# An axial-attention block with eight sequences as its softmax unit, and PSUM banks shared among the stages

### What does this kernel compute?

```python
def _mha(x, qw, qb, kw, kb, vw, vb, pw, pb, rel):          # x: 8 x 128 x 56 x 56
    q, k, v = (_conv1x1(w, b, x) split into NH=4 heads of HD=128, per row)
    att = einsum('bhndi,bhndj->bhnij', q, k) * HD ** -0.5
    att = softmax(att + bias[None, None], axis=-1)
    out = einsum('bhnij,bhndj->bhnid', att, v)
    return _conv1x1(pw, pb, out) + x

ax, ay = split(x, 2, axis=1)
ax = _mha(ax, ...)
ay = _mha(ay.transpose(0, 1, 3, 2), ...).transpose(0, 1, 3, 2)
net = _conv1x1(cp_w, cp_b, concatenate([ax, ay], axis=1)) * ls1 + x
h = gelu(_conv1x1(m1_w, m1_b, net))
out = _conv1x1(m2_w, m2_b, h) * ls2 + net
```

### What does the change do?

The unit of the attention is now a step of eight sequences (a block); a phase has two steps instead of four quads. The scores of a step fill two banks, and the DVE operations of the softmax and the exponential work on 896 columns at once. The two banks of the scores are also those of the query products, so a query waits for the bias addition (`added`) or for ACT's copy of the query two before it. Four query products follow each other in a step. There are four banks of weighed inputs, two of which take the projections also, and the banks of the transposed probabilities are those of the MLP. `u` has one buffer instead of two, and `below` is gone: the subtraction is done in place in `score`. The MLP's stages are placed anew: both contractions of the last block and the compression in the even step, the expansions in the odd one. The number and shapes of the matmuls are unchanged.

```diff
-        u = sb("u", [P, 2, ROWS, NH, L])
-        score = sb("score", [QR, QW])
-        below = sb("below", [QR, QW])
+        u = sb("u", [P, ROWS, NH, L])
+        score = sb("score", [QR, 2, QW])
...
-        ps_score = bank("ps_score")
-        ps_pt = bank("ps_pt")
-        ps_z = [bank("ps_z0"), bank("ps_z1")]
-        ps_un = [bank("ps_un0"), bank("ps_un1")]
+        ps_s = ctx.enter_context(nc.psum_tensor("ps_s", [P, 2, 512], F32))
+        ps_un = [ps_s[:, 0], ps_s[:, 1]]
+        ps_z = [bank(f"ps_z{n}") for n in range(4)]
+        ps_o = ps_z[0:2]
         ps_mlp = [bank("ps_mlp0"), bank("ps_mlp1")]
+        ps_pt = ps_mlp
...
@@ tensor @@
+            def query(q, hs, br, h):
+                s = 2 * q + hs
                 pe.wait_ge(xhi_made[hs], q + 1)
+                pe.wait_ge(xlo_made, s + 1)
+                if known(s):
+                    if h < 2:
+                        pe.wait_ge(added, s)
+                    else:
+                        pe.wait_ge(u_out, 4 * s + h - 1)
...
+                three(ps_un[h % 2][:, 0:BLK], u_hi[:, br, h], u_lo[:, br, h], x_hi[:, hs, :], x_lo[:, hs, :],
                       True, True).then_inc(u_done, 1)
...
             def phase(q, cur, prev, later, c=None, buf=0):
+                s = 2 * q
+                scores(s + 1, 1)
+                if c is not None and known(c):
+                    pe.wait_ge(hid_made, 4 * c)
+                probs_t(s)
+                if later is not None:
+                    for h in range(NH):
+                        query(q + 1, 0, later[0], h)
+                if c is not None and known(c):
+                    probs_read(s)
+                    contract(c - 1, 0)
+                    contract(c - 1, 1)
+                if prev is not None:
+                    project(s, prev[0], 0, 1 - buf)
+                    project(s, prev[0], 1, 1 - buf)
+                if c is not None:
+                    if not known(c):
+                        probs_read(s)
+                    compress(c)
+                weigh(s, 0)
+
+                s = 2 * q + 1
+                if later is not None:
+                    scores(s + 1, 0)
+                if c is not None:
+                    pe.wait_ge(net_made, 2 * c + 2)
+                probs_t(s)
+                if later is not None:
+                    for h in range(NH):
+                        query(q + 1, 1, later[0], h)
+                if c is not None:
+                    probs_read(s)
+                    expand(c, (0, 1))
+                if prev is not None:
+                    project(s, prev[0], 2, 1 - buf)
+                    project(s, prev[0], 3, 1 - buf)
+                if c is not None:
+                    expand(c, (2, 3))
+                weigh(s, 1)
...
@@ scalar @@
             def phase(q, cur, prev, later, after, c=None, buf=0):
+                s = 2 * q
+                probs_hi(s)
+                if later is not None:
+                    for h in range(NH):
+                        query_out(s + 2, h, later[0])
+                exps(s + 1)
+                if c is not None:
+                    split_cpin(c, 0, hid, mo)
+                    split_cpin(c, 1, hid, mo)
+                rows_hi(q, 0)
+                rows_hi(q, 1)
+                if prev is not None:
+                    project_out(s, 0, *prev)
+                    project_out(s, 1, *prev)
+                z_out(s, 0, buf)
+
+                s = 2 * q + 1
+                probs_hi(s)
+                if later is not None:
+                    for h in range(NH):
+                        query_out(s + 2, h, later[0])
+                if after:
+                    columns_hi(q + 2, 0)
+                if later is not None:
+                    exps(s + 1)
+                if c is not None:
+                    nc.scalar.activation(warm[:, :], cols[:, 0:1], ACT.Gelu)
+                    hidden(c, 0, ps_mlp[0])
+                    hidden(c, 1, ps_mlp[1])
+                if prev is not None:
+                    project_out(s, 2, *prev)
+                    project_out(s, 3, *prev)
+                if c is not None:
+                    hidden(c, 2, ps_mlp[0])
+                    hidden(c, 3, ps_mlp[1])
+                    if later is not None:
                         nc.scalar.activation(warm[:, :], cols[:, 0:1], ACT.Exp)
+                z_out(s, 1, buf)
...
@@ vector @@
             def phase(q, cur, later, c=None, buf=0):
+                s = 2 * q
+                if known(q):
+                    weighed_lo(s - 1, 1, 1 - buf, 0)
+                softmax_a(s + 1, cur[0])
+                probs_lo(s)
+                if known(q):
+                    weighed_lo(s - 1, 1, 1 - buf, 1)
+                softmax_s(s + 1)
+                if c is not None:
+                    split_cpin_y(c, hid, mo[:, 0:2], mo[:, 2:4])
+                if later is not None:
+                    columns_hi(q + 1, 1)
+                if c is not None and known(c):
+                    add_out(c - 1, 0, nets[0], ps_mlp)
+                softmax_b(s + 1)
+                if c is not None:
+                    if known(c):
+                        add_out(c - 1, 1, nets[0], ps_mlp)
+                    add_net(c, nets[0], ps_mlp, 16 * c + 16, mo[:, 0:2])
+
+                s = 2 * q + 1
+                weighed_lo(s - 1, 0, buf, 0)
+                if later is not None:
+                    softmax_a(s + 1, later[0])
+                probs_lo(s)
+                weighed_lo(s - 1, 0, buf, 1)
+                if later is not None:
+                    softmax_s(s + 1)
+                    softmax_b(s + 1)
+                if c is not None:
+                    hidden_hi(c, 0, 2)
+                    hidden_lo(c)
...
+                    add_input_y(then, hid if later is not None else cpin_late)
+                if c is not None:
+                    hidden_hi(c, 2, 1)
+                    hidden_hi(c, 3, 1)
```

More of the change, by code:

```diff
@@ L223, in tail_arrived, with projected @@
             return x_tail
+        def projected(c):
+            if isinstance(c, int) and c >= FIRST:
+                return 8 * (PHASES - 2 + (c - FIRST) // 2) + 4
+            return 8 * (c + LAG) - 4
         def known(v, least=1):
@@ L304, in _, with rows, columns_of, phase @@
             load_tail(0)
[L306 to L318, removed]
+            def rows(q, hs, br, blk):
+                sp.wait_ge(xthi_made, 2 * q + hs + 1)
+                sp.wait_ge(xtlo_made, 2 * q + hs + 1)
+                load_rows(hs, br, blk)
+            def columns_of(s, hs, br, blk):
+                sp.wait_ge(xlo_made, s + 1)
+                sp.wait_ge(s_done, s + 1)
+                load_columns(hs, br, blk)
+            def phase(q, later, after, c=None):
                 if later:
-                    rows(0)
-                    cols_of(0)
+                    columns_of(2 * q + 1, 1, later[0], 2 * later[1] + 1)
+                    for hs in range(2):
+                        rows(q, hs, later[0], 2 * later[1] + hs)
                 if c is not None and known(c):
                     store(c - 1, nets[0])
-                if later:
-                    rows(1)
                 if c is not None:
@@ L329, in phase @@
                     load_tail(c + 1)
[L330 to L341, removed]
+                if after:
+                    columns_of(2 * q + 2, 0, after[0], 2 * after[1])
+            columns_of(0, 0, attended(1)[0], 2 * attended(1)[1])
+            for q in range(7):
+                phase(q, attended(q + 1), attended(q + 2), q - LAG if q >= LAG else None)
+            with sp.Fori(0, 22) as i:
+                phase(2 * i + 7, (1, i + 5), (0, i + 3), 2 * i + 1)
+                phase(2 * i + 8, (0, i + 3), (1, i + 6), 2 * i + 2)
+            for q in range(51, PHASES):
+                phase(q, attended(q + 1) if q + 1 < PHASES else None, attended(q + 2) if q + 2 < PHASES else None,
+                      q - LAG)
+            sp.wait_ge(s_done, STEPS)
             load_tail(FIRST + 1, xs, late_in)
@@ L409, in probs_t @@
[L409 to L440, removed]
@@ L442, in query, with scores @@
[L442 to L452 removed]
+            def scores(s, hs):
+                pe.wait_ge(u_out, 4 * s + 4)
+                for kk in range(2):
+                    for pair in range(2):
+                        for hp in range(2):
+                            for sq in range(2):
+                                n = 4 * kk + 2 * sq + pair
+                                at = ((kk * 2 + pair) * 2 + sq) * L
+                                for h in range(2):
+                                    last = mm(ps_s[PAD * h:PAD * h + L, hp, at:at + L], u[:, n, 2 * hp + h, :],
+                                              xs[:, hs, n * L:(n + 1) * L], start=True, stop=True)
+                last.then_inc(s_done, 1)
@@ new lines, in probs_t @@
+            def probs_t(s):
+                pe.wait_ge(prob_made, s + 1)
+                for kk in range(2):
```

(126 more changed lines are left out.)

402 lines of the change are left out of this document (149 added, 253 removed).

### Where does the old version spend its time?

The page is one execution under the profiler, slowest core; times in us unless marked ns, Lnnn a source line. Parts: engine busy times, 40 slices in busy tenths (PEclk is TensorE's granted clock), DMA queues, the critical chain, the costliest instruction groups (busy, mean ns, idle before and its releaser), DMA issues.

```text
span 1865.4 us, 54544 instructions
## 1 busy us (share of the span) xinstructions
PE 1822.5 (98%) x18208; PEld 1657.8 (89%) x18208; DVE 1674.8 (90%) x2783; ACT 1283.1 (69%) x2508; POOL 691.2 (37%) x568
## 2 busy tenths in 40 slices
PE   7888999999999999999999999999999999999998
PEld 5677999999999999999999999999999999999877
DVE  6889999999999999999999999999999999999865
ACT  4767777777776777777777767776777777777631
POOL 1422433433333333333333333333333333333343
PEclk9999999999999999999999999999999999999999
DMA  4111112121211111111212121111111121212111
GB/s 131 41 31 41 61 51 69 49 69 49 69 44 59 54 59 59 59 59 49 69 49 69 49 67 43 62 55 59 59 59 59 49 69 49 69 46 67 38 60 50
DMA packets 54275, 107.26 MB, mean 58 GB/s; under 512 B 7632, under 2 KB 27088, under 8 KB 54224
## 3 DMA queue, kind: packets, MB, share of 16 engines
q1 hardware_dynamic: 54080, 106.56, 18.1%
q10 hardware_dynamic: 144, 0.02, 0.0%
HBM read 80.86 MB, written 25.69 MB: 57 GB/s over the span
## 4 chain that ended last, share of the span: by engine, by line
PE 92%; DVE 3%; issue 2%; DMA 1%; POOL 1%; ACT 1%; SPq 0%; DVEq 0%; ACTq 0%
PE ps_score L405 11%; PE ps_mlp L366 11%; PE ps_mlp L364 11%; PE ps_mlp L365 11%; PE ps_z L437 10%; PE ps_un L364 10%; PE ps_un L366 10%; PE ps_un L365 10%; PE ps_pt L416 6%; DVE z_lo L854 1%; DVE score L811 1%; DVE row_max L816 1%; PE ps_z L364 0%; DVE hid_hi L905 0%; ACT u L634 0%
## 5 line engine op out<-in xcount | busy, mean ns | idle before, releaser
L1032 POOL TENSOR_TENSOR xt_lo<-xt,xt_hi 128x512 fp32r<-128x512 f32 x112 | 144.1, 1287 | 439.9 <-ACT xt_hi L646 439.9
L634 ACT ACTIVATE u<-ps_un,u_bias 128x448 f32<-128x448 f32 x448 | 266.6, 634 | 27.6 <-PE ps_un L366 22.5
L854 DVE TENSOR_TENSOR z_lo<-ps_z,z_hi 128x448 fp32r<-128x448 f32 x448 | 256.9, 615 | 0.2 <-ACT z_hi L666 0.2
L364 PE MATMUL ps_un<-z_hi,o_lo 128*128 128x224 f32 x896 | 245.6, 274 | 9.6 <-DVE z_lo L854 7.9
L666 ACT ACTIVATE z_hi<-ps_z 128x448 fp32r<-128x448 f32 x448 | 220.5, 544 | 37.9 <-PE ps_z L437 33.9
L365 PE MATMUL ps_un<-z_lo,o_hi 128*128 128x224 f32 x896 | 245.9, 274 | 0.0
L366 PE MATMUL ps_un<-z_hi,o_hi 128*128 128x224 f32 x896 | 245.7, 274 | 0.0
L839 DVE TENSOR_TENSOR prob<-expd,row_rec 120x448 f32<-120x448 f32 x224 | 237.6, 1061 | 7.7
L1027 POOL TENSOR_TENSOR x_lo<-xs,x_hi 128x448 fp32r<-128x448 f32 x112 | 144.3, 1288 | 268.5 <-DVE x_hi L805 235.5
L405 PE MATMUL ps_score<-xs,u 128*56 128x56 f32 x7168 | 233.6, 218 | 0.3 <-issue 0.3
L405 PEld LDWEIGHTS ps_score<-xs,u 128*56 128x56 f32 x7168 | 204.4, 132 | 26.0 <-issue 0.7
(11 more groups left out here) (152 smaller groups left out, 4932.7 us busy)
## 6 DMA issues: line engine op xcount, KB each, us to landing
xs<-xseq SPq DMA_DIRECT2D x112, 224.0 KB, 2.7
xt<-xtok SPq DMA_DIRECT2D x224, 112.0 KB
x_tail<-xtail SPq DMA_DIRECT2D x53, 448.0 KB, 3.3
out<-net SPq DMA_DIRECT2D x53, 448.0 KB, 2.5
xs<-xtail SPq DMA_DIRECT2D x3, 448.0 KB, 3.9
out<-u SPq DMA_DIRECT2D x3, 448.0 KB, 2.7
ay<-wq SPq DMA_DIRECT2D x2, 256.0 KB, 4.1
ay<-wk SPq DMA_DIRECT2D x2, 256.0 KB, 5.0
```

The lines of the kernel that those rows point to most:

```text
L364: mm(ps, w_lo, a_hi, start=first, stop=False)
L634: nc.scalar.activation(u[:, hs, :, h, :], ps_un[bk][:, 0:BLK].rearrange("p (s i) -> p s i", i=L), ACT.Identity, bias=u_bias[:, br, h:h + 1 ...
L854: nc.vector.tensor_tensor(weighed(z_lo, buf, k, sq), weighed_ps(sq), weighed(z_hi, buf, k, sq).bitcast(F32), ALU.subtract).then_inc(made, 1)
```

### How fast was the old version?

| | value |
|---|---|
| median of 3 runs | 1866.67 us (1864.14 to 1870.12) |
| the profiled execution's own time | 1867.22 us |
| its span | 1865.4 us |
| mean granted TensorE clock, of full speed | 0.997 |
| PE busy | 1822.5 us, 98% |
| PEld busy | 1657.8 us, 89% |
| DVE busy | 1674.8 us, 90% |
| ACT busy | 1283.1 us, 69% |
| POOL busy | 691.2 us, 37% |
| chain of waits: PE's share | 92% |
| chain of waits: DVE's share | 3% |

### Faster or slower?

Change in run time: +10.5%.

The kernel after took 2061.55 us (median of 4 runs, 2056.61 to 2069.72) against 1866.07 us before (median of 4): 1.105 times as long, with a 95% interval of 1.1016 to 1.1084. That is 195 us more.

The account below looks back on a forecast made before the run. The prediction took PE to bound the kernel; stands of 1.6 + 0.7 + 1.0 less 0.6 for joins made 2.7 us a phase, 140 us over some 52 phases, or 2007 us. It predicted 2000 us, between 1890 and 2090.

Parts of the forecast that it names:

- PE bounds: Whole kernel: PE shows no idle time between 230 and 1000 us, so a 32 us phase is the sum of its instructions.
- DVE's saved time: Softmax on DVE: one 896-column operation about 1.1 us, against 0.62 us for each of 448; the saving is off the path.
- The joins: Between groups of matmuls on PE: half of the joins go, on the path, saving an estimated 0.6 us a phase.
- The first query: After each step's transposes on PE: stands about 0.5 us, plus 0.5 to 0.9 us in one step of two; 1.6 in the sum.
- The mechanism of the score banks: At the first query: DVE's 1.1 us addition starts 0.2 us after the transposes, which cover only 0.8 us; stand about 0.5 us.
- the table load: On ACT in one step of two, before copying weighed inputs: delays DVE and so the first query another 0.5 to 0.9 us.
- The third query: Four queries over two banks go at ACT's copying pace, so the third stands 0.3 us; 0.7 us in the phase sum.
- the second output addition: Before the compression, even step: DVE reaches it about 14.5 us in, PE about 12.5; PE stands up to 2 us, half counted.
- The sum: Per phase: 1.6 + 0.7 + 1.0 less 0.6, or 2.7 us; over some 52 phases 140 us, giving 2007 us.
- The way to the other side: DVE, with some 10% less work, runs ahead; joins outweigh short query stands: 1845 us; chance 0.12 for faster by over 0.3%.

### Why was the prediction right in its direction, and what it missed?

The main cause of the measured outcome: with the larger unit and the shared banks, PE comes to stand 4.4 us in each phase of 32 us behind work of DVE, ACT and SyncE, where it had shown no idle time. Three waits make nearly all of it: queries that go into the banks of the scores and so wait for the bias addition, the compression behind an output addition that DVE makes after the softmax's multiplication, and a residual addition that waits for a store which SyncE issues after four row loads. With these three undone (the queries moved to banks of weighed inputs, the output addition ahead of the softmax's sum, the store ahead of the row loads), and all else of the change kept, the kernel took 1887.5 us, against 2061.6 with them and 1866 before.

- **PE bounds, the matmuls stay, DVE's saved time is worth nothing.** Right: DVE is busy 197 us less and the kernel takes 195 us more. But DVE's time came to count in the kernel after, because PE waits for it at fixed places: with the wide softmax operations split in halves again, the kernel took 2151.7 us.
- **The joins save about 0.6 us a phase.** It fits: 0.5 us in the kernel after and 0.6 in the one with the three waits undone, both as what is left when the stands are taken off the phase. The joins themselves were not measured.
- **The first query stands 0.5 us in each step, and in one step of two 0.5 to 0.9 us more, for ACT's table load.** The mechanism of the score banks was right, and so was the table load, which was put too high; the odd step had a wait that the prediction lacked. The stands were 0.9 us in the even step, which is the one behind the table load, and 1.5 us in the odd one. With the store put ahead of the row loads, and nothing else, they were 0.9 and 0.55 us: the odd step then stands what was forecast, the even one 0.35 us more, and there DVE stands idle 1.3 us for ACT's copy, which starts right after the table load. The other 0.95 us of the odd step were the store, which held the residual addition ahead of the bias addition. With it undone the kernel took 2010.0 us, 51.6 us less. The prediction traced the bank's readers but never asked what else the operations ahead of the bias addition wait for, SyncE's queue among them.
- **The third query stands 0.3 us.** Right, 0.3 us twice a phase.
- **DVE reaches the second output addition about 14.5 us into the even step and PE stands up to 2 us, half of which overlaps the other stands.** It stood 1.4 us in the kernel after, and all of it counts in the phase. The order on DVE was read rightly, but DVE starts that addition 12.7 us into the even step, not 14.5, while PE arrives at 12.2. One reason is the multiplication: it took 1.44 us and not 2. The 1.09 us for 448 columns that were doubled are a mean of operations of 0.62 us and of others of 0.83 and 1.44 us, which ran beside POOL. That what PE gains earlier is lost there was seen in a run: with the queries moved off the score banks its idle time at the compression grew from 1.25 to 1.57 us. But with the addition moved ahead of the softmax's sum the kernel took 2057.0 us, 4.6 less only. The waits stand in one loop: with one gone, the store still held the next residual addition, so that by the phases with a whole clock 0.8 of the 1.4 us were won; and behind the longer stand at the next query the clock fell in 22 of 49 phases, 1.5 us each, which took nearly all of the rest (some 33 us, an estimate).
- **The sum, 2.7 us a phase, 2007 us, or about 2000.** Measured 3.85 us a phase and 2061.6 us. By terms: 2.4 us at the first queries instead of 1.6, 0.6 at the third queries instead of 0.7, 1.4 at the compression instead of 1.0, less 0.5. The missing term is the store behind the row loads, 0.95 us at the odd step's first query and 1.1 us a phase when it is undone alone; the table load, put too high (about 0.6 us against 0.35), hid a part of it, and that the two partly cancelled was luck.
- **The way to the other side, DVE running ahead with less work.** It didn't come. What DVE does ahead of each hand-over, and not its whole amount of work, was the limit: it stood idle 28% of the span.

What stays open: how the 174 us divide among the three edits. Alone they gave 5 us (about 37 without the falls of the clock), 39 and 52 us, the first two together 78, and all three 174, so no share belongs to one of them. A kernel with the third queries' stand and the probabilities' banks mended as well was not made.

### What carries over to other kernels?

When two stages come to share a bank, the writer of the one waits for the last reader of the other, and that reader's place in its own engine's order counts more than its duration: follow it back through every wait, DMA stores and the issuing queue's order included. A single edit on such a loop can show nearly nothing (5 us here, where the next wait took a part of the gain and falls of the clock most of the rest) while all of them together give nearly everything back (174 us), so the waits are to be taken away together before one is declared harmless. Look at the granted clock of an edit that disappoints. A larger unit saves fixed costs on the vector engine, but makes each hand-over longer (a bias addition of 1.08 us instead of 0.62); in this kernel, where the matrix engine had no idle time before, what counted was whether it had enough work between the hand-overs. And a mean in a table of instructions can mix two durations: look at single ones before scaling it.

### What did the runs show of the hardware?

The clock gave a stand a second price. In the kernel with only the output addition moved ahead, PE had 1.71 us of idle time before the odd step's first query in 49 phases, and in 22 of them it was granted about half its clock right behind it (0.53 from 801.3 to 804.7 us). In the kernel with the softmax operations in halves it idled 2.5 us before the compression, the clock fell behind every one of these stands in the loop, and the window behind one shows 0.50, the 1.2 GHz level. In such a fall matmuls of 448 columns start 0.37 us apart instead of 0.20. Behind the 1.25 us at the compression of the kernel after the clock did not fall. The phases of the kernel with only the output addition moved ahead are 35.0 us at a whole clock and 36.5 with the fall. Why the same 1.71 us was followed by a fall in some phases and not in others, no run shows. The Trainium skill, "TensorE: Matmul & The Clock Gate", section "What's actually happening", says that the slow level is the default and that activity lifts it; by that, the trace agrees.

DVE's multiplication takes longer while POOL makes low parts. In the kernel before, between 230 and 1700 us, all 46 multiplications of 448 columns with no POOL operation beside them took 0.62 us; all 138 that overlapped one took 0.83 to 0.9 us (46) or 1.4 to 1.5 (92). Of 896 columns one takes 1.09 us alone, and 1.44 us in the kernel after (2.08 with the output addition early) while POOL makes its low parts of the rows, whose own mean rose from 1.29 us before to 1.70. DVE alone and beside POOL in the kernel before, then alone in the kernel after, then beside POOL in the kernel with the output addition early:

```profile
1025.88 0.62 DVE L839 TENSOR_TENSOR prob<-expd,row_rec 120x448 f32<-120x448 f32 x1
1011.45 1.45 DVE L839 TENSOR_TENSOR prob<-expd,row_rec 120x448 f32<-120x448 f32 x1
```

```profile
1028.28 1.09 DVE L859 TENSOR_TENSOR prob<-expd,row_rec 120x896 f32<-120x896 f32 x1
```

```profile
722.28 2.08 DVE L859 TENSOR_TENSOR prob<-expd,row_rec 120x896 f32<-120x896 f32 x1
```

That the two engines hinder each other is read from what ran at the same time; no run took it apart.
